# Transposes of the identity in TensorE's waits, and one context load moved among the rows of zeros

## What was changed

`awake(bk, n)` writes `n` transposes of the identity into a bank; `awake_in` waits first until the bank of a coming result is free and writes into that. They are called once in the routing of body `B`, twice in its second phase, between the plan and the first slot, three times ahead of layer 2's first body, and in layer 2 ahead of the first two projections, the first two turns of the projection's norm and the transposed scores of the first eight quads. The waits for `gi`, `yk_in` and `comb` ahead of layer 2 are new on TensorE. On the queue of loads, `kv_next(3)` moves ahead of the rows of zeros, and `kv_next(4)` moves from body `B + 1` to behind the fourth of the eight.

```diff
@@ loads
                 if b == B + 1:
-                    for n in range(4, 8):
+                    for n in range(5, 8):
                         kv_next(n)
...
                     kv_next(1)
                     kv_next(2)
+                    kv_next(3)
 
                     sp.wait_ge(zeroed, 1)
                     sp.wait_ge(zrow_ok, 2)
...
                                      zero.unsqueeze(1).broadcast_to([P, NEW // P, D])).then_inc(padded, 16)
-                    kv_next(3)
+                        if e == 3:
+                            kv_next(4)
@@ TensorE
+            def awake(bk, n):
+
+                for _ in range(n):
+                    pe.transpose(bk[:, 0, 0:P], ident[:], ident[:])
+
+            def awake_in(W, c, i, n):
+
+                W.free(pe, c, i)
+                awake(W.ps(i), n)
...
                     if b == B and i == 5:
                         ahead(1)
+                        awake_in(FA, b - 2, N2T, 4)
...
                     scoreT(HA, q + 3, raised(q + 2))
+                    if b == B:
+                        awake_in(WA, q + 2, SUMS, 4)
                     weighted(HA, q + 2)
...
                     lin(FA, b, CTXW, cT, wx)
+                if b == B:
+                    awake_in(WA, q + 3, SUMS, 4)
                 if heads:
                     weighted(HA, q + 3)
...
             WA.out(pe, 0, AHEAD + 12)
             WA.out(pe, 0, AHEAD + 13)
+            pe.wait_ge(plan, 11)
+            awake(bank[0], 26)
...
                 before()
+                if 0 <= Q < 8:
+                    if Q > 0:
+                        HC.W.out(pe, Q - 1, TURN)
+                    awake_in(WC, Q, TURN, 4)
                 if quad(Q - 1):
                     scoreT(HC, Q - 1, tops)
...
                 def b1():
+                    if -1 <= b < 1:
+                        awake_in(FC, b + 1, SSM, 10)
                     if has(b + 1):
                         pe.wait_ge(scan_ok, b + 2)
                         lin(FC, b + 1, SSM, yT, wout)
...
                     if has(b + 1):
+                        if -1 <= b < 1:
+                            awake_in(FC, b + 1, X4T, 12)
                         pe.wait_ge(x4_ok, b + 2)
                         turn(FC, b + 1, X4T, x4)
...
             lin(FC, 0, V1, cT, wv1)
+            pe.wait_ge(gi, 1)
+            awake(bank[0], 14)
+            pe.wait_ge(yk_in[0], 32)
+            awake(bank[0], 12)
+            pe.wait_ge(comb, 1)
+            awake(bank[0], 14)
             for b in BODIES:
                 body(b)
```

## What the kernel has to compute

```
# layer 1
x = layernorm(x + attention_8_heads(x))
x = layernorm(x + cross_attention(x, ctx, lens) @ W + b)
h = x + attention_16_heads(rmsnorm(x))
x = layernorm(h + moe_top2_of_8(rmsnorm(h)))      # each token to two experts
# layer 2
y[t] = tanh(a) * y[t-1] + b * x[t]                # a scan over the tokens
x = layernorm(x + y @ w_out + b_out)
x = layernorm(x + attention_16_heads(q=x, k=ctx, v=ctx))
x = layernorm(x + ffn_of_one_expert_of_8(x))      # one expert per sequence
```

## Where the time went without the edit

| | before |
|---|---|
| median of 3 runs | 1260.62 us (1259.4 to 1260.74) |
| the profiled execution | 1260.69 us, span 1258.9 us |
| TensorE busy | 1154.1 us, 92% |
| VectorE busy | 601.0 us, 48% |
| ScalarE busy | 511.5 us, 41% |
| GpSimd busy | 194.5 us, 15% |

### Its profile

One profiled execution on the slowest core, in us unless ns is written; L12 is line 12 of the kernel. 1 busy time (PEld: TensorE's weight loads), 2 busy tenths in 40 slices (PEclk: granted clock), 3 DMA queues, 4 the chain that ended last, 5 costly groups with the idle time before them and its releaser, 6 DMA issues. The chain is left out here.

```text
span 1258.9 us, 20831 instructions
## 1 busy us (share of the span) xinstructions
PE 1154.1 (92%) x7306; PEld 835.9 (66%) x7306; DVE 601.0 (48%) x2148; ACT 511.5 (41%) x1297; POOL 194.5 (15%) x261
## 2 busy tenths in 40 slices
PE   7999999999999999987799999995688999999986
PEld 6777777777777777674555655663455666667765
DVE  3254646555454646553511111113566666676531
ACT  4345545353445445324122222221254545554641
POOL 0101121211211211310100000003322132321010
PEclk9999999999999999999799999998688999999999
DMA  6202011020202011035311111112111333233222
GB/s 214 76 1 76 14 32 66 26 76 26 76 18 76 27 59 43 18 120 191 114 40 51 42 47 45 44 46 65 46 48 35 98 111 110 61 99 98 76 89 88
DMA packets 56056, 84.60 MB, mean 67 GB/s; under 512 B 9619, under 2 KB 38675, under 8 KB 54803
## 3 DMA queue, kind: packets, MB, share of 16 engines
q1 hardware_dynamic: 52882, 74.87, 18.4%
q0 software_dynamic: 3072, 8.39, 2.1%
HBM read 62.69 MB, written 20.55 MB: 66 GB/s over the span
## 5 line engine op out<-in xcount | busy, mean ns | idle before, releaser
L1085 PE MATMUL bank<-s_w,s_tT 128*128 x312 | 142.1, 599 | 0.6 <-ACT s_tT L979 0.6
L1006 ACT ACTIVATE s_w<-bank,s_mcol 128x256 f32<-128x256 f32 x256 | 96.9, 489 | 52.0 <-PE bank L1085 51.6
L1972 DVE CUSTOM_DVE_ANT_0 s_w<-bank,s_ki 128x256 f32<-128x256 f32 x256 | 90.6, 419 | 18.8 <-PE bank L1085 18.7
L1085 PEld LDWEIGHTS bank<-s_w,s_tT 128*128 128x128 f32 x312 | 56.9, 193 | 57.9 <-issue 57.9
L837 ACT ACTIVATE s_probs<-bank,s_nmax 128x256 f32<-128x256 f32 x128 | 59.4, 470 | 83.1 <-DVE s_nmax L1794 83.1
L1085 PE MATMUL bank<-s_xT,s_wq 128*128 128x256 f32 x336 | 83.9, 392 | 5.9 <-DMA s_xT<-in_cT 2.6
L1085 PEld LDWEIGHTS bank<-s_xT,s_wq 128*128 128x128 f32 x336 | 62.3, 195 | 17.4 <-issue 3.6
L1085 PE MATMUL bank<-s_probsT,s_V 128*128 128x256 f32 x256 | 68.5, 391 | 2.5 <-ACT s_probsT L909 1.4
L1085 PE MATMUL bank<-s_KT,s_QT 128*128 128x256 f32 x256 | 66.6, 384 | 1.1 <-ACT s_probs L837 1.1
L1794 DVE TENSOR_REDUCE s_nmax<-bank 128x2 f32<-128x512 f32 x64 | 44.1, 689 | 42.3 <-PE bank L1085 41.7
L1085 PE MATMUL bank<-s_wo,s_OT 128*128 128x256 f32 x256 | 60.4, 385 | 0.7 <-ACT s_OT L913 0.7
(11 more groups left out here) (298 smaller groups left out, 2339.5 us busy)
## 6 DMA issues: line engine op xcount, KB each, us to landing
s_w<-in_w SPq DMA_DIRECT2D x24, 512.0 KB, 5.6
s_x<-rows_by_expert SPq DMA_DIRECT2D x39, 128.0 KB, 2.0
expert_out<-s_nT SPq DMA_DIRECT2D x39, 128.0 KB, 1.7
s_QT<-in_W SPq DMA_DIRECT2D x16, 256.0 KB, 3.3
s_OT<-in_W SPq DMA_DIRECT2D x4, 1024.0 KB, 6.2
s_w<-in_W SPq DMA_DIRECT2D x16, 256.0 KB, 3.1
s_w<-in_W SPq DMA_DIRECT2D x4, 1024.0 KB, 6.4
s_cT<-in_cT SPq DMA_DIRECT2D x14, 256.0 KB, 3.0
```

The source lines that it names most:

```text
L1006: ins = a.activation(ring1[4 * (Q % 2) + g][:, t, :], hs_ps[g][:, t, :], ACT.Exp, bias=mcol[:, c, t:t + 1])
L1085: return pe.matmul(o, l, rh, start=(k == 0), stop=(k == n - 1))
L1972: ins = v.tensor_tensor_reduce(junk[g][:, t, :], hs_ps[g][:, t, :], mask1[:], -1.0, BIG, ALU.add, ALU.min, nmp[Q % 2][:, t, 32 * g + spare ...
```

## Expected

TensorE was taken to bound most of the kernel, a chain the start of layer 2. Net 5 us from layer 2 and about 4 us from the plan made 9 us less: 1251.5 us, range 1243 to 1259 us.

## On the chip

New time over old: 0.9948, so faster.

The changed kernel took 1253.97 us (median of 4 runs, 1252.28 to 1254.75) beside 1260.55 us for the kernel before (4 runs). The ratio is 0.9948, 95% interval 0.9931 to 0.9965: 6.6 us faster. The forecast was 9 us faster, with a range of 1243 to 1259 us.

What follows compares the result with a forecast made beforehand.

Steps and rivals of the forecast that it cites:

- The context load: Around the plan: loading the context tile earlier removes up to 2.56 us of TensorE's waiting, counted as 1 us.
- the heads' chain: Work following the context tile's wait; the reason only 1 us of up to 2.56 us was counted.
- The clock around the plan: Added transposes there speed the first expert matmuls, 1.8 us, and the output projection, half of 1.8 us counted.
- the first slot's products: First expert matmuls behind the plan: fall from 5.37 to 3.60 us, 1.8 us on the path.
- the output projection: Around the plan: falls from 3.78 to 1.99 us; half of 1.8 us counted, its clock depending on four-transpose bursts.
- the forecast's largest term here: Around the plan: first expert matmuls fall from 5.37 to 3.60 us, worth 1.8 us on the path.
- Layer 2: From 880 to 980 us: 15 us of faster matmuls, 10 us path, 6.5 us reached, less 1.5 us: net 5 us.
- the eight bursts of four: Ahead of layer 2's transposed scores: 0.55 us each at full clock, partly in waits, taking back 1.5 us.
- strongest way to the other side: Clock falls anyway, added transposes delay work, context load holds back zero rows: 1264 us; chance of slower 0.07.

Runs made afterwards that it cites:

- the changed kernel's second profile: The changed kernel as it is, run again on a third chip beside the kernels with fewer transposes: 1255.80 us, ratio 0.9954 to the kernel before.

## Afterwards

### Why the size was right and the place was not

**What made the kernel faster.** The gain of 6.6 us (1260.55 to 1253.97 us) comes from around the plan, from a removed wait for a load and a higher clock. With the moved load and the 38 transposes there, and none in layer 2, the kernel took 1252.55 us beside 1260.34 us, ratio 0.9938 (0.9918 to 0.9958), as fast as the whole change in the same rounds or faster (1255.80 us, 0.9954, 0.9937 to 0.9971). Layer 2's 116 transposes alone made it slower: 1263.65 us beside 1259.2 us, ratio 1.0033 (1.0015 to 1.0052). In the two traces, counted from a key projection early in layer 1, the first expert slot comes 5.6 us sooner: 2.5 us at the products that had waited for the load, and 3.1 us between these and the slot, where 34 of the 38 transposes stand. The slot's own products gave 1.7 us more.

**The context load: mechanism right, size too small.** The forecast saw TensorE wait 2.56 us for a context tile while rows of zeros filled the transfers, and counted 1 us, as the heads' chain would take the rest back. With the load moved alone the wait was gone, and the time was 3.8 us less (1255.4 beside 1259.2 us, ratio 0.9971, 0.9953 to 0.9988, which is 1.5 to 5.9 us). The heads' chain took nothing back: the next three waits of TensorE are 0.46, 0.30 and 1.23 us with and without the move. In four of six profiles with the load moved, the products that had waited come 2.5 to 2.6 us sooner.

**The clock around the plan: mechanism right, terms off.** The forecast summed 1.8 us for the first slot's products and 0.9 us for the output projection. Those 38 transposes alone gave 3.8 us (1255.41 beside 1259.2 us, ratio 0.9973, 0.9950 to 0.9996, which is 0.5 to 6.3 us, so the 2.7 us lies in it). The windows from 540 to 640 us read clock 0.86 before and 0.97 after. Most of the gain lies ahead of the first slot. From the context tile's products to that slot it took 45.6 to 45.7 us in five profiles with these transposes and 44.6 us in the sixth. Of the three profiles without them two read 48.8 and 48.9 us and the one with the load moved alone 46.7 us, so up to 2 us of this also depends on where the clock happened to fall. The output projection counted whole (3.78 to 1.99 us): it ran in 1.99 us in all six profiles with the bursts of four ahead of it, and in 3.78 us in all three without. The products that give the ranks, which the forecast left out, fell from 0.86 and 1.43 us to 0.51 and 0.81 us; in other profiles with the transposes they took up to 0.86 and 0.87 us, and with the load moved alone 0.61 and 0.81 us, so not all of that is the transposes' doing. The burst of 26, the forecast's largest term here, did less: 5.37 us for the first slot's products became 3.69 us in two profiles and stayed at 5.1 to 5.4 us in four others, with the same order of work and the same wait of 1.6 us behind the burst. The Trainium skill, "TensorE: Matmul & The Clock Gate", Part 1, says that the array's clock is throttled by default and that activity releases it, and that the gate's window runs freely, not from the kernel's start. By that, one burst can fall well or badly from one execution to the next; these six profiles agree, at 3.69 or above 5.1 us, though they don't show the window itself.

**Layer 2: this step failed.** The forecast estimated that a full clock would take 15 us off TensorE's work there, called two thirds of it path and two thirds of that reached, and came to 6.5 us less 1.5 us for the bursts. The stage in fact stayed as long as it was: from its first value projection to the last product 386.15 us before, and 384.77 and 386.87 us in two profiles of the changed kernel, where four kernels with no transposes in layer 2 read 383.10 to 387.40 us. Three things stood in place of the step:

- *The transposes used up what the clock gave.* With the load and the plan's transposes in both kernels, layer 2's transposes raised the clock from 855 to 985 us from 0.79 to 0.87. TensorE's own products took 87.2 us in place of 95.7 us, 8.5 us less, and the 116 transposes took 18.1 us, while VectorE and ScalarE did the same 308 and 116 instructions. The forecast priced only the eight bursts of four (0.55 us each, 1.5 us in all) and took all others to lie in waits; a burst of four took 0.60 to 0.66 us at full clock and 1.06 us at half. The others do lie in waits in the first sequence's chain, up to the second turn (the transposes of the norm's output behind the projection), which takes 21.84 us from layer 2's first value projection in place of 22.68 us. The ones after it stand in the stream. In the changed kernel's second profile the 0.85 us gained up to that turn was gone when the second projection ended (45.39 us, and 45.08 us before), as the burst of ten ahead of it took 2.34 us with no idle time to fill.
- *The clock fell anyway, and then a burst overran its wait.* With layer 2's transposes alone, the ten ahead of the first projection took 2.40 us at a low clock, and the projection began 4.24 us after the turn ahead of it, in place of 3.35 us. This was the forecast's strongest way to the other side, named there with 1264 us for the whole kernel; it came about in this part of it.
- *Another engine ended the wait next.* The projection fell from 3.78 to 1.99 us, but the addition behind it also needs a bias sum from GpSimd. Before, that sum ended 0.4 us ahead of the projection; now it ended 1.44 us after it, behind four gather issues of 0.95 to 1.04 us each. From the projection's start to the turn 1.79 us of faster matmuls left 0.43 us. With the sum put ahead of the gathers, the distance from the projection's end to the turn fell from 5.1 to 3.8 us, which shows the cause. The same page of the Trainium skill says that GpSimd's queue is strictly first in, first out; the trace agrees, with the sum at 875.49 us although its input was there at 870.51 us.

**The total.** 9 us was forecast and 6.6 us measured. Around the plan the forecast was nearly 4 us too low (4 us beside 7.8 us), in layer 2 at least 3.6 us too high (5 us beside 1.4 us in the first pair of traces, nothing or a loss in the runs). That the two nearly cancel is luck. What remains open is whether layer 2's transposes cost anything beside the rest: 1255.80 and 1252.55 us have overlapping intervals. Alone they cost 4.4 us, more than their profile shows in layer 2 (386.24 us, as before), so where all of that goes was not settled.

### What to carry to other kernels

Before filling a wait of TensorE to hold its clock, look at whose result ends the next wait: faster matmuls pay only up to the next engine's own finish, here 0.43 of 1.79 us. Fill waits that are longer than the burst even at the low clock (ten transposes took 1.31 us at full clock and 2.40 us while it was low) and leave the stream itself alone; compare what the other engines got done in a fixed stretch, not the clock. A wait of 2.56 us for a load was worth 2.5 us in most traces here, as the waits behind it did not grow, and moving a load is cheap to try first.

### What the hardware showed unexpectedly

- The same 26 transposes, 3.03 us long and followed by the same wait of 1.6 us, left the next products at 3.69 us in two profiles and at 5.1 to 5.4 us in four.
- A clock held at 0.87 in place of 0.79 over 130 us got no more work done on VectorE and ScalarE in them: it took 8.5 us off TensorE's own products, and the transposes that held it took 18.1 us.
- On a second chip 35 runs of the kernel before took 1254.49 to 1266.11 us, where four runs on the first had given 1259.4 to 1260.74 us. Mean clocks of single runs went with it (1254.93 us at 0.966, 1262.34 us at 0.958). Here a difference of 3 us could not be read from a few runs.
